# Decoder layer on eight cores: weight scale steps for two pieces at once, a second bank for the last values, the last down product in column halves, other instruction orders

**Profiler page.** One profiled execution on the slowest core, in us unless ns is written; L12 is line 12 of the kernel. 1 busy time (PEld: TensorE's weight loads), 2 busy tenths in 40 slices (PEclk: granted clock), 3 DMA queues, 4 the chain that ended last, 5 costly groups with the idle time before them and its releaser, 6 DMA issues.

```text
span 117.5 us, 2003 instructions; the slowest of 8 cores (116.5 to 117.5 us)
## 1 busy us (share of the span) xinstructions
PE 99.0 (84%) x520; PEld 79.4 (68%) x520; DVE 97.7 (83%) x335; ACT 72.0 (61%) x185; POOL 92.7 (79%) x137
## 2 busy tenths in 40 slices
PE   3008999899999877699999999798969799999991
PEld 0008978447778654688989788585837577898870
DVE  0453699999999999999999999976999999998301
ACT  4022463699967038949995879948589249467220
POOL 6870058798699599799899999899899999997700
DMA  3799999930000000000000000000000000010111
GB/s 75 172 309 212 244 356 343 309 129 0 0 6 0 0 0 0 3 6 0 0 0 0 0 0 0 6 0 0 0 0 6 0 0 0 6 45 0 45 45 45
DMA packets 3370, 6.92 MB, mean 59 GB/s; under 512 B 463, under 2 KB 1948, under 8 KB 3232
## 3 DMA queue, kind: packets, MB, share of 16 engines
q1 hardware_dynamic: 3360, 6.80, 19.6%
HBM read 6.28 MB, written 0.52 MB: 58 GB/s over the span
## 4 chain that ended last, share of the span: by engine, by line
DVE 39%; PE 38%; issue 6%; DMA 6%; POOL 5%; ACT 3%; SPq 1%; DVEq 0%; POOLq 0%; ACTq 0%
PE ps L1264 9%; PE ps L1021 6%; DMA early<-rank_weights 6%; PE ps L1023 5%; PE ps L1022 5%; PE ps L1215 3%; DVE by_rank L1488 3%; DVE early_low L1396 3%; DVE X L1539 2%; DVE nT_low_parts L1396 2%; PE ps L1253 2%; DVE ps L1682 2%; DVE w_max L1645 2%; PE ps L1046 2%; PE ps L1029 2%
## 5 line engine op out<-in xcount | busy, mean ns | idle before, releaser
L495 POOL TENSOR_TENSOR raw<-raw,w_rounder 128x352 f32<-128x352 f32 (+1 forms) x12 | 11.3, 948 | 1.9 <-ACT w_rounder L659 1.8
L1021 PE MATMUL ps<-gate_up_high,early_high 128*128 128x512 f32 (+1 forms) x24 | 9.7, 404 | 2.4 <-DVE early_low L1396 1.6
L1264 PE MATMUL ps<-wd,hqT 128*128 128x256 f32 x48 | 11.2, 382 | 0.2 <-DVE X L1717 0.2
L500 POOL TENSOR_TENSOR raw<-raw,w_rounder 128x352 f32<-128x352 f32 (+1 forms) x12 | 10.5, 876 | 0.2
L490 POOL TENSOR_TENSOR raw<-raw,w_scales 128x352 f32<-128x352 f32 (+1 forms) x12 | 10.0, 848 | 0.6 <-DVE w_scales L1654 0.5
L1264 PEld LDWEIGHTS ps<-wd,hqT 128*128 128x128 f32 x48 | 8.8, 190 | 1.6 <-issue 0.5
L1215 PE MATMUL ps<-V,probT 128*128 128x256 f32 x40 | 9.3, 379 | 0.0
L442 POOL TENSOR_TENSOR rstd<-var_eps,minus_half 128x2 f32<-128x2 f32 x4 | 2.8, 704 | 8.1 <-DVE var_eps L1412 8.0
L1023 PE MATMUL ps<-gate_up_high,early_low 128*128 128x512 f32 (+1 forms) x24 | 9.0, 377 | 0.0
L1022 PE MATMUL ps<-gate_up_low,early_high 128*128 128x512 f32 (+1 forms) x24 | 9.0, 375 | 0.0
L1021 PE MATMUL ps<-nT_high_parts,early_high 128*128 128x512 f32 (+2 forms) x24 | 8.6, 359 | 0.3 <-DVE early_low L1396 0.3
(11 more groups left out here) (182 smaller groups left out, 360.5 us busy)
## 6 DMA issues: line engine op xcount, KB each, us to landing
raw<-ffn_weights SPq DMA_DIRECT2D x2, 704.0 KB, 11.3
early<-attention_weights SPq DMA_DIRECT2D x1, 1024.0 KB, 9.5
raw<-ffn_weights SPq DMA_DIRECT2D x1, 768.0 KB, 12.6
X<-x_tiles SPq DMA_DIRECT2D x2, 256.0 KB, 4.1
early<-wk_wq SPq DMA_DIRECT2D x1, 512.0 KB, 5.3
X<-x_tiles SPq DMA_DIRECT2D x1, 512.0 KB, 9.6
y_tiles<-X SPq DMA_DIRECT2D x4, 128.0 KB, 1.7
early<-winv SPq DMA_DIRECT2D x1, 256.0 KB, 5.2
```

Of the source, the lines that this page charges most:

```text
L495: g.tensor_tensor(r, r, m, ALU.add).then_inc(w_added, 1)
L500: g.tensor_tensor(r, r, m, ALU.subtract).then_inc(w_rounded, 1)
L1021: mm(o, wh, mh, start=start, stop=False, **kw)
L1264: last = mm(ps[:, DOWN_BANK, 0:D], hqT[:, s % 2, k * P:(k + 1) * P], wd[:, k * D:(k + 1) * D], start=(k == 0), stop=(k == KI - 1))
```

**Timings so far.**

| | before |
|---|---|
| time, median of 3 runs | 128.71 us (119.34 to 129.31) |
| profiled execution, own time | 119.28 us |
| its span, slowest core (all cores) | 117.5 us (116.5 to 117.5) |
| busy, VectorE / GpSimd / ScalarE | 97.7 / 92.7 / 72.0 us |
| busy, TensorE matmul / weight load | 99.0 / 79.4 us |

**Computes.**

```python
x = x + attn(layernorm(x))       # linear mixing: projections, cumulative sums over tokens, products by rank
x = x + xattn(layernorm(x), ctx) # softmax attention over earlier tokens and 77 context rows, with a sigmoid gate
x = x + ffn(layernorm(x))
...
def fp4_quant_dequant(x):        # blocks of 16 along the last dimension
    scale = jnp.maximum(jnp.max(jnp.abs(xb), axis=-1, keepdims=True) / 6.0, 1e-12)
    idx = jnp.searchsorted(_MID, jnp.abs(xb / scale))
    return (_GRID[idx] * jnp.sign(xb) * scale).reshape(shape)
def fp4_linear(x, w):
    return jnp.einsum('bsk,nk->bsn', fp4_quant_dequant(x), fp4_quant_dequant(w))
h = silu(fp4_linear(x, w_gate)) * fp4_linear(x, w_up)   # 256 -> 704
return fp4_linear(h, w_down)                            # 704 -> 256
```

**Patch.** The weights' maxima, scales and inverses are taken for two neighbouring pieces by one instruction each, six pairs in place of twelve pieces; scaling and rounding stay by piece, and wait for the pair. The values of slot 3 go to bank 4 and wait for the last exponential, not for the mixing of slot 2. The down product of the last slot is made in two column halves in banks 5 and 0, each with its own sum and its own store. The instructions of all five queues stand in new orders; two steps `carry_on(1, ., 1)`, whose results nothing reads, are gone. Cut to its core, with VectorE's new order shown up to the mixing's products:

```diff
-W_MAX_ROOM = 33
+PAIR_ROWS = [4] * (GATE_UP_PIECES // 2) + [16] * ((NPIECE - GATE_UP_PIECES) // 2)
+W_MAX_ROOM = 55
...
+        def pair_piece(t, j):
+            lo, n = PIECES[2 * j]
+            return t[:, lo:lo + 2 * n]
+
+        def pair_scales(row, j):
+            lo, n = PIECES[2 * j]
+            return w_scales[:, row - 1, lo // QBLOCK:(lo + 2 * n) // QBLOCK]
+
...
-        def piece_maxima(q):
-            b = 2 if q < GATE_UP_PIECES else 8
-            n = PIECES[q][1] // QBLOCK // b * (b + 1)
-            return w_max[:, q * W_MAX_ROOM:q * W_MAX_ROOM + n].rearrange("p (a b) -> p a b", b=b + 1)[:, :, 0:b]
+        def pair_maxima(j):
+            b = PAIR_ROWS[j]
+            n = 2 * PIECES[2 * j][1] // QBLOCK // b * (b + 1)
+            return w_max[:, j * W_MAX_ROOM:j * W_MAX_ROOM + n].rearrange("p (a b) -> p a b", b=b + 1)[:, :, 0:b]
...
-        PV_BANK = 7
+        PV_BANK = (7, 7, 7, 4)
...
         DOWN_BANK = 5
+        LAST_BANKS = (5, 0)
...
-            for s in range(PAIRS):
+            for s in range(PAIRS - 1):
                 sp.wait_ge(out_ready, s + 1)
                 sp.dma_start(d_out[s], X[:, own(s), :]).then_inc(stored, 16)
-            sp.wait_ge(stored, 16 * PAIRS)
+            for half in range(2):
+                c = slice(half * P, (half + 1) * P)
+                sp.wait_ge(out_ready, PAIRS + half)
+                sp.dma_start(d_out[PAIRS - 1][:, c], X[:, own(PAIRS - 1), c]).then_inc(stored, 16)
+            sp.wait_ge(stored, 16 * (PAIRS + 1))
...
             def w_scale(q):
-                pool.wait_ge(w_inv, q + 1)
+                pool.wait_ge(w_inv, q // 2 + 1)
...
             def values(s):
...
+                elif s == 3:
+                    pe.wait_ge(exp_made, 4)
                 else:
                     pe.wait_ge(mixed, s)
-                mm(ps[:, PV_BANK, 0:D], probT[0:C, s % 2, 0, :], ctx_rows[:], start=True, stop=False)
+                mm(ps[:, PV_BANK[s], 0:D], probT[0:C, s % 2, 0, :], ctx_rows[:], start=True, stop=False)
                 for m in range(1, 2 * s + 3):
-                    last = mm(ps[:, PV_BANK, 0:D], probT[:, s % 2, m, :], V[:, m - 1, :], start=False, stop=(m == 2 * s + 2))
+                    last = mm(ps[:, PV_BANK[s], 0:D], probT[:, s % 2, m, :], V[:, m - 1, :], start=False, stop=(m == 2 * s + 2))
...
             def down(s, c):
...
                 elif c == 0:
                     pe.wait_ge(out_ready, s)
+                    if s == PAIRS - 1:
+                        pe.wait_ge(hy_made, s * NCH + 1)
+                if s < PAIRS - 1:
+                    for k in h_part_turns(s, c):
+                        last = mm(ps[:, DOWN_BANK, 0:D], hqT[:, s % 2, k * P:(k + 1) * P], wd[:, k * D:(k + 1) * D],
+                                  start=(k == 0), stop=(k == KI - 1))
+                    if k == KI - 1:
+                        last.then_inc(down_made, 1)
+                else:
+                    for half, bank in enumerate(LAST_BANKS):
+                        for k in h_part_turns(s, c):
+                            last = mm(ps[:, bank, 0:P], hqT[:, s % 2, k * P:(k + 1) * P], wd[:, k * D + half * P:k * D + (half + 1) * P],
+                                      start=(k == 0), stop=(k == KI - 1))
+                        if k == KI - 1:
+                            last.then_inc(down_made, 1)
...
             values(2)
             turn_prob(3, 2)
+            warm_for_x(2)
             values(3)
             turn_x(0)
-            warm_for_x(2)
             gate_up(0, 0)
...
             gate_up(0, 2)
             gate_up(1, 0)
-            warm_for_x(2)
-            warm_for_x(2)
             turn_x(2)
...
             turn_x(3)
+            warm_for_x(2)
+            warm_for_x(2)
+            turn_h(0, 0)
             gate_up(2, 2)
-            turn_h(0, 0)
-            turn_h(0, 1)
             gate_up(3, 0)
             gate_up(3, 1)
+            turn_h(0, 1)
             turn_h(0, 2)
...
             turn_h(1, 0)
+            gate_up(3, 2)
             turn_h(1, 1)
-            gate_up(3, 2)
...
-            turn_h(3, 0)
             down(2, 0)
             down(2, 1)
             down(2, 2)
+            turn_h(3, 0)
...
-            def w_maxima(q):
-                ve.wait_ge(in_raw[q // 4], 16)
-                v.tensor_reduce(piece_maxima(q), in_max_rows(blocks(piece(raw, q)), q), AX.X, ALU.max, apply_absolute_value=True).then_inc(w_maxed, 1)
-
-            def w_scales_of(q):
-                ve.wait_ge(w_maxed, q + 1)
-                v.tensor_scalar(in_max_rows(piece_scales(2, q), q), piece_maxima(q), TIE_DOWN / FP4_TOP, SCALE_FLOOR, ALU.mult, ALU.max).then_inc(w_scale_made, 1)
-                v.tensor_scalar(in_max_rows(piece_scales(1, q), q), piece_maxima(q), 1.0 / FP4_TOP, SCALE_FLOOR, ALU.mult, ALU.max).then_inc(w_scale_made, 1)
-
-            def w_inverses(q):
-                ve.wait_ge(w_scale_made, 2 * q + 1)
-                v.reciprocal(piece_scales(3, q), piece_scales(2, q)).then_inc(w_inv, 1)
+            def w_maxima(j):
+                ve.wait_ge(in_raw[j // 2], 16)
+                v.tensor_reduce(pair_maxima(j), in_pair_rows(blocks(pair_piece(raw, j)), j), AX.X, ALU.max, apply_absolute_value=True).then_inc(w_maxed, 1)
+
+            def w_scales_of(j):
+                ve.wait_ge(w_maxed, j + 1)
+                v.tensor_scalar(in_pair_rows(pair_scales(2, j), j), pair_maxima(j), TIE_DOWN / FP4_TOP, SCALE_FLOOR, ALU.mult, ALU.max).then_inc(w_scale_made, 1)
+                v.tensor_scalar(in_pair_rows(pair_scales(1, j), j), pair_maxima(j), 1.0 / FP4_TOP, SCALE_FLOOR, ALU.mult, ALU.max).then_inc(w_scale_made, 1)
+
+            def w_inverses(j):
+                ve.wait_ge(w_scale_made, 2 * j + 1)
+                v.reciprocal(pair_scales(3, j), pair_scales(2, j)).then_inc(w_inv, 1)
...
+            def last_half(half):
+                s, c = PAIRS - 1, slice(half * P, (half + 1) * P)
+                ve.wait_ge(down_made, s + 1 + half)
+                v.tensor_tensor(X[:, own(s), c], ps[:, LAST_BANKS[half], 0:P], X[:, own(s), c], ALU.add).then_inc(out_ready, 1)
...
             aggregate1(2)
             aggregate1(3)
             variances1(2)
+            proj_low(0)
             variances1(3)
-            proj_low(0)
             normalise1(2)
             proj_low(1)
+            shift1_of(2)
+            shift1_of(3)
             normalise1(3)
+            scan(0, 0)
             w_maxima(0)
             w_maxima(1)
+            w_scales_of(0)
+            w_scales_of(1)
+            w_inverses(0)
+            w_inverses(1)
+            carry_on(0, 0, 0)
+            scan(0, 1)
+            carry_on(0, 0, 1)
+            carry_on(0, 1, 0)
+            xn_turned_low(2)
+            bilinear(0)
+            xn_turned_low(3)
+            others(0)
+            carry_on(0, 1, 1)
+            add_ranks(0)
             w_maxima(2)
-            shift1_of(2)
-            scan(0, 0)
-            shift1_of(3)
-            w_scales_of(0)
-            carry_on(0, 0, 0)
-            w_inverses(0)
             w_maxima(3)
-            w_scales_of(1)
             w_scales_of(2)
             w_scales_of(3)
-            w_inverses(1)
-            scan(0, 1)
-            carry_on(0, 0, 1)
+            scan(1, 0)
+            scan(1, 1)
+            carry_on(1, 0, 0)
+            carry_on(1, 1, 0)
+            bias_in_parts()
             w_inverses(2)
             w_inverses(3)
-            carry_on(0, 1, 0)
-            xn_turned_low(2)
-            xn_turned_low(3)
-            carry_on(0, 1, 1)
-            w_maxima(4)
-            w_maxima(5)
-            w_scales_of(4)
-            w_scales_of(5)
-            w_inverses(4)
-            bilinear(0)
-            w_maxima(6)
-            others(0)
-            scan(1, 0)
-            w_scales_of(6)
-            w_inverses(5)
-            w_inverses(6)
-            carry_on(1, 0, 0)
-            bias_in_parts()
-            add_ranks(0)
-            scan(1, 1)
-            carry_on(1, 0, 1)
-            carry_on(1, 1, 0)
             trilinear(0)
...
-            rescaled_h(2, 2)
+            last_sum(1)
             rescaled_h(3, 0)
-            last_sum(1)
             rescaled_h(3, 1)
             rescaled_h(3, 2)
             last_sum(2)
-            last_sum(3)
+            last_half(0)
+            last_half(1)
 
     return nc
```

More of the change, by code:

```diff
@@ L559, in _ @@
             w_add(3)
+            w_rescaled(0)
+            w_rescaled(1)
+            w_scale(4)
             w_subtract(2)
@@ L570, in _ @@
             w_subtract(4)
+            w_rescaled(3)
             powers_of(2)
+            w_scale(7)
+            w_add(5)
+            w_subtract(5)
             values(0)
             values(1)
+            powers_of(3)
+            w_add(6)
             values(2)
-            w_rescaled(3)
-            add_hid(0)
[L577 to L581, removed]
+            values(3)
+            values(4)
+            values(5)
+            w_add(7)
```

(145 more changed lines are left out.)

217 lines of the change are left out of this document (92 added, 125 removed).

**Outcome.** New time over old: 1.0225, so slower.

The changed kernel takes 122.19 us (median of 4 runs, 121.42 to 122.59). Its ratio to the kernel before is 1.0225 (95% interval 1.0167 to 1.0282): some 2 to 3 us slower.

What follows compares the result with a forecast made beforehand. VectorE was taken to bound the kernel up to attention, then TensorE, VectorE in the feed-forward, and TensorE at the end. 119.28 - 1.8 (VectorE's savings) - 0.3 (the end) gives 117.2 us, range 114.3 to 127.0.

Steps and rivals of the forecast that it cites:

- 3.6 us of VectorE's time: VectorE's paired steps: scalings save 2.0 us, reductions and reciprocals 1.2, two dropped carries 2 x 0.233; 3.6 us in all.
- Half of it on the path: Of VectorE's saved 3.6 us, some lies behind TensorE's chain and is worth nothing; half, 1.8 us, was counted.
- New orders may move a microsecond either way: The queues' new instruction orders: could make the kernel a microsecond faster or slower.
- 24 cost about 2.6: the same: Last down product in column halves: 24 matmul records at 0.11 us cost about 2.6, against 2.84 us whole.
- 0.3 us from the sum behind it: Kernel's end: first half's sum and store hide behind the second half, and the last sum is shorter; 0.3 us gained.
- The wait for the sum of slot 2: At the last down product: this wait was to stay, since bank 5 is kept.
- Bank 4 was counted as nothing: Moving the last values to bank 4 was counted as nothing gained.
- The strongest way to the other side: Paired steps hold VectorE longer, delaying the mixing chain; later weights reach the feed-forward late; ends slower, about 122.5 us.

**Why the prediction was wrong.**

The forecast was 117.2 us, 1.7% below the profiled run of the kernel before; the kernel takes 122.19, a ratio of 1.0225 (1.0167 to 1.0282). It is slower where it was to be faster, and slower by over 2%, which comes nearest, had been given the smallest chance, 0.15.

**The main cause: VectorE steps with two inputs in SBUF now meet GpSimd's instructions.** The forecast priced what the change removes, and let all that stays keep its duration, a term put at nothing without a reason. But the change shifts VectorE against GpSimd, and 15 steps that it doesn't touch (the low parts of the turned weights, VectorE's rescalings) took 3.0 us more than their shortest durations after, against 1.1 before. When such a step of 352 columns starts inside a GpSimd operation on a whole tile it ends 0.38 us after that one: up to 1.06 us in place of 0.49. Three of them, 0.86, 0.91 and 0.83 us, stand in the chain that ended last. With these steps replaced by stand-ins, steps of about the same length that read one SBUF tensor (their results left out), the changed kernel stands at 1.0113 of the kernel before, while the same replacement leaves the kernel before at 0.9985. With the change's structure (pairs, second bank, column halves, without the two carries) and every queue in the order of the kernel before, the same replacement goes from 1.0201 to 1.0035. So these meetings are 1.66 of the 2.01 points (per cent of the time before) that the structure costs in the old orders, and 1.12 of the 2.25 points that the whole change costs; 0.15 less of each, if what the kernel before gains by the replacement is taken off. The 1.12 is rather too little: the traces show that the changed kernel with stand-ins meets GpSimd on half of its cores at another step. On the other half the time from VectorE's first scan to its last sum falls from 99.0 to 97.2 us, against 95.9 before: 1.8 of the 3.1 us lost in that stretch.

**The failed step of the sum: "3.6 us of VectorE's time", worked out from mean durations.** Small neighbouring instructions overlap. In the kernel before the scalings are listed with 0.17 us each, and start 0.08 us apart (VectorE's timeline, core 4; start us, us):

```profile
51.29 0.17 DVE L1649 TENSOR_SCALAR w_scales<-w_max 128x22 f32<-128x22 f32 x1
51.37 0.17 DVE L1650 TENSOR_SCALAR w_scales<-w_max 128x22 f32<-128x22 f32 x1
```

In the kernel after, for two pieces at once, they start 0.11 us apart (the same view):

```profile
20.62 0.19 DVE L1676 TENSOR_SCALAR w_scales<-w_max 128x44 f32<-128x44 f32 x1
20.73 0.19 DVE L1677 TENSOR_SCALAR w_scales<-w_max 128x44 f32<-128x44 f32 x1
```

The Trainium skill has this in "Perfetto Trace Analysis", section "Optimizing Scalar/DVE Operations": the profiled latency holds a part that overlaps with the next instruction. The trace agrees: 0.17 us listed, 0.08 from start to start. By start-to-start spacing (mean of all cores, where the next instruction follows without a pause) the four kinds give back:

| | before | after | saved | forecast |
|---|---|---|---|---|
| scalings | 24 x 0.080 | 12 x 0.108 | 0.6 us | 2.0 |
| reductions | 8 x 0.418 + 4 x 0.461 | 4 x 0.790 + 2 x 0.847 | 0.3 us | 1.2 with the next |
| reciprocals | 8 x 0.185 + 4 x 0.203 | 4 x 0.320 + 2 x 0.370 | 0.3 us | |
| two carries | 2 x 0.157 | 0 | 0.3 us | 0.5 |

That is 1.5 us, not 3.6; half of it on the path, as the forecast counted, would have been 0.8 us and not 1.8. The growth of the steps that stayed, 1.9 us, is more than the whole saving.

**"Half of it on the path."** The runs give no gain at all: with the meetings taken away and the old orders kept, the structure is at 1.0035 (0.9997 to 1.0073). A pair's reduction keeps VectorE for 0.79 us at a stretch in place of 0.42.

**"New orders may move a microsecond either way"** held as a bound. In the old orders the structure stands at 1.0201, in the new ones at 1.0225, each within the other's interval. With the stand-ins the new orders stand at 1.0113 and the old ones at 1.0035, about a microsecond to the bad; that is a matter of the slowest core, as the mean span of all cores differs by 0.2 us only (118.15 and 117.94 us).

**The last product in halves: "24 cost about 2.6: the same", and 0.3 us from the sum behind it.** The halves, 24 matmuls of 128 columns, take 2.96 us, the whole, 12 of 256, took 2.84; the last sum takes 0.29 in place of 0.42. The gain of 0.13 and the loss of 0.12 cancel, so the term of 0.3 us is zero. The wait for the sum of slot 2 was forecast to stay, and it went: before, four records of the last slot's turns stood between slot 2's product and the last one, and TensorE then waited 0.17 us; after, in the new order, six stand there (0.66 us) and it doesn't wait. Bank 4 was counted as nothing, rightly: before, the last values waited for the value rows, ready at 75.56 us, and the bank was free at 75.51 (core 7).

**The strongest way to the other side** was named with the right time, 122.5 us, and mostly the wrong mechanism: paired steps that hold VectorE longer and delay the mixing chain. What holding alone can cost is shown by the structure in the old orders with stand-ins: 1.0035, against 0.9985 for the kernel before with the same replacement, so half a point; and 96.2 against 95.7 us from the first scan to the last sum. In the trace of the changed kernel the first attention logits of the median core come only 0.3 us later than before, the third 1.9 us, and the first gate and up product 2.4 us. Most of the loss arises between 53 and 82 us, and the held steps of the chain lie at 58.9, 64.3 and 66.8.

**What is left, and what stays open.** With the 15 steps replaced and the new orders kept, 1.1 points remain. In the profiled run half of the cores have a meeting that the changed kernel has not: the scaling of the third and the fourth slot's input, with two inputs in SBUF, takes 0.95 and 1.07 us there in place of 0.42 and 0.57, and those cores end 1.0 us later, counted from the first scan. As the time is the slowest core's, that can be most of the 1.1 points; no run took this meeting away, so its share is not shown. On the other half the new orders take 97.2 us from the first scan to the last sum, where the old ones take 96.2; but their first scan starts at 18.5 us in place of 19.8 (mean of the cores), which makes up for it. TensorE's order in the feed-forward isn't what is left: put back alone, it left the kernel at 122.01 us (122.19 with the new order), and 121.18 against 120.82 with the stand-ins. Nor is it GpSimd's clearing of zero rows at the start, which after the change lies under VectorE's first normalisation: put later, with the stand-ins in place, it let that step fall from 1.26 back to 0.41 us, but the ratio stayed (1.0107 against 1.0113). The orders of VectorE, GpSimd and ScalarE were not tried one by one, so where the new orders lose that 1.0 us stays open. Why the old phase of VectorE against GpSimd was the better one can't be read from the change; it showed only in the trace.

**What to carry to other kernels.**

Price small VectorE instructions in a row by the distance from start to start, not by the mean of one: here 0.08 us and not 0.17. After any change of VectorE's work, look first at the groups that the change does not touch: where steps with two inputs in SBUF have grown, they meet GpSimd, and a phase that was good by chance is lost. Stand-ins that read one SBUF tensor of the same size, put into both the old and the new kernel, tell what such meetings cost. Then look in the traces of the kernels with stand-ins for other steps with two inputs that meet GpSimd in their turn, core by core: here a start some 10 ns earlier or later decided half a microsecond.

**What the runs showed of the hardware.**

A VectorE step with two inputs in SBUF that starts inside a GpSimd tensor operation on 192 or more columns is not slowed in proportion: it ends 0.38 us after that operation does with 352 columns, and 0.42 after it with 384, whether it began 0.04 or 1.0 us into it (before, after and the structure in the old orders, all cores; a step that starts in GpSimd's last 0.1 us or so keeps its 0.48 to 0.55 us). The engine that comes second is the one held: a rounding step of GpSimd with 384 columns took 1.15 us when it started 0.13 us behind a VectorE step, and one of the same size 0.91 elsewhere. Where the two start together, a few nanoseconds decide: 11 ns ahead, VectorE took 0.42 us and GpSimd 0.95; 4 ns behind, VectorE took 0.95 and GpSimd 0.67. The exception is GpSimd's inverse root of one column: it started first and was held all the same (0.67 to 0.84 us in place of 0.55) by VectorE's step inside it, which took 0.51 to 0.52. A memset on GpSimd left the two-input step alone (0.49 us), but a one-input normalisation of 256 fp32 columns over memsets took 1.26 us, and 0.41 again once the memsets came later; the Trainium skill, in "SBUF — State Buffer", section "Who interferes with whom", tells of the 2-port modes that the one that comes second "fully blocks", which agrees with it; that the normalisation runs in such a mode no run here shows.
